# Cross-attention and a mixture of experts on one core: a new order for batch 0's preparation, attention's last batches and the first shared block

## The chip, the cores and the metric

The kernel runs on one core of one Trainium2 chip. A core has five engines that work through their own instruction queues and wait for each other on semaphores: TensorE (PE in the profile, with PEld for its weight loads), VectorE (DVE), ScalarE (ACT), GpSimd (POOL) and SyncE (SP), which here issues nearly all transfers. The metric is the device time of one execution in microseconds, lower is better.

## The reference, cut to what matters

```python
x = x + cross_attention(layernorm(x), ctx)      # x 32 x 112 x 512, ctx 32 x 375 x 512
x = x + ffn(layernorm(x))

def cross_attention(x, cond):                   # 16 heads of 32
    q = qdq(x) @ qdq(wq).T + bq                 # qdq: int8 fake quantisation of each row
    k, v = split(cond @ wkv.T + bkv)
    o = softmax(q k / sqrt(32)) v
    return qdq(o) @ qdq(wp).T + bp

def ffn(h):
    x = w_norm * rms_normalised(h)              # 3584 tokens
    probs = softmax(x @ w_router)               # 32 experts, 4 for a token, 256 slots each
    routed = sum over the 4 of prob * (silu(x @ w_gate[e]) * (x @ w_up[e])) @ w_down[e]
    shared = (silu(x @ sw_gate) * (x @ sw_up)) @ sw_down       # hidden width 1408
    return h + routed + sigmoid(x @ w_shared_gate) * shared

def qdq(w):                                     # s is the scale of a row
    s = max(max(abs(w), axis=-1) / 127, 1e-8)
    return clip(round(w / s), -127, 127) * s
```

## The kernel before

Products of float32 accuracy are made of three passes: each operand is split into a rounded high part and a low rest (high by ScalarE, low by VectorE), and `three` (its matmuls stand under line 55) multiplies high by high, high by low and low by high. So each operand costs an activation and a subtraction before PE can use it, and a product of 128 rows over 512 contraction values is 12 matmuls.

**Attention** runs one batch of 112 rows per step, as a software pipeline: step s prepares batch s+1 (`ctx`, `v`, `k`, `q` turns in two PSUM banks), attends batch s, finishes batch s-1 (tail) and routes batch s-2. `ORDER` gives each engine its order of named pieces in a step, by hand. S are the scores of four heads, M the maxima of two heads on VectorE, E the exponentials of two heads on ScalarE, T a transposition of probabilities on PE with a copy out of PSUM by ScalarE, PV the product with v. Ahead of step 0, batch 0 is prepared: wkv is turned in eight units, ctx in four, wq and wp are quantised by VectorE, and the scales of their rows are written to DRAM and read back as a broadcast (`wscale`, `scale`), because PE's output has them along its columns.

**Attention's end.** `FINAL` gives each engine's order for the last attended batch (31), the tails of 30 and 31, and the routing of 29 to 31. Pieces of the shared expert's block 0 (`HeadBlock`, 512 tokens) are put in between: G, U and D are its gate, up and down products for one of 11 column blocks, L the Silu and H the product with up (VectorE, in a high and a low part), X and W the splits of its x and weights, Wg0 for the gate weights of pair 0. A pair is two column blocks; the weights stand in a ring of two slots. `hgu0`, `hd0`, `hx`, `hgate` and `hbase` are SP's loads, `w0`, `w1` and `slots0`, `slots1` those of the first two experts, V0 to V2 and R0, R1 the splits for expert 0, and Y0 to Y3 add the head's output to the rows kept in DRAM. All named pieces of one engine are executed in the order written, so a piece that waits holds up all behind it.

**Experts** run one after the other, with the next one's weights loaded and split beside the current products. **Shared blocks 1 to 6** follow, each with 11 column blocks: gate and up products, Silu, product, down product. While block 1 runs, its weights (three loads for each of the ranges of column blocks in `RANGES`) are split, and the routed rows are picked from DRAM by GpSimd and added on VectorE (`combine`). `act_first` and `dve_first` split block 1's x and its first range from within the last expert. The first Silu of block 1 waits until all expert rows are stored (`y_stored`).

## Time and profile before

| what | us |
|---|---|
| median of 3 runs (2311.81 to 2314.97) | 2314.02 |
| profiled execution, device time | 2322.88 |
| its span from the first to the last instruction | 2321.1 |
| PE busy in the span | 2227.9 (96%) |
| VectorE, ScalarE, GpSimd busy | 1348.3, 1128.2, 732.6 |
| mean granted clock of TensorE, of full speed | 0.983 |

All times of rows are microseconds from the span's start. Busy time is the union of an engine's instructions; PE's pipelined matmuls make it look busy up to its last modelled end. "Idle before" a row is followed by what ended it. The granted clock is 1.00 for 2.4 GHz and 0.50 for 1.2 GHz. Lines (L55) are those of the kernel before.

### The profile page before, as it was taken

The page shows a single profiled execution, that of the slowest core. Times are in us where ns is not written, and L with a number is a line of the kernel's source. Part 1 is how long each engine was busy: PE and PEld are TensorE (multiplying, and loading weights), DVE is VectorE, ACT ScalarE, POOL GpSimd, SP SyncE. Part 2 cuts the span into 40 slices and gives each one's busy share as a digit, 9 for nine tenths or more (in the row PEclk, how much of TensorE's full clock was granted, in tenths as well). Part 3 has the DMA queues.
Part 4 walks back from the last instruction along what each step waited for, and adds up shares of the span by engine and source line. Part 5 has one row for each costly group of instructions (what it writes and reads, how often), then busy time and mean ns, then how long its engine had stood idle before and what let it go on. Part 6 is the DMA issues. An engine that isn't in the chain of part 4 may idle for free.

```text
span 2321.1 us, 48231 instructions
## 1 busy us (share of the span) xinstructions
PE 2227.9 (96%) x16404; PEld 1891.1 (81%) x16404; DVE 1348.3 (58%) x2889; ACT 1128.2 (49%) x2683; POOL 732.6 (32%) x836
## 2 busy tenths in 40 slices
PE   6999999999999999999968999999997999999999
PEld 4788888888888888888756799999996888888887
DVE  4466666666666656666646477677666543434434
ACT  2667667667666666676653255555553110110100
POOL 1133443443444444444404133222224311211110
PEclk9999999999999999999978999999998999999999
DMA  5111121121121121111223577677677432223121
GB/s 131 35 56 60 43 65 50 49 66 50 49 66 47 53 62 45 58 58 45 73 68 120 170 242 247 224 239 249 230 233 260 139 93 73 84 72 99 54 73 37
DMA packets 167913, 241.86 MB, mean 104 GB/s; under 512 B 53456, under 2 KB 96464, under 8 KB 167856
## 3 DMA queue, kind: packets, MB, share of 16 engines
q1 hardware_dynamic: 149680, 194.89, 26.6%
q0 software_dynamic: 18176, 46.21, 6.8%
q8 instruction: 36, 0.59, 0.1%
q14 instruction: 21, 0.17, 0.0%
HBM read 193.64 MB, written 47.41 MB: 104 GB/s over the span
## 4 chain that ended last, share of the span: by engine, by line
PE 91%; DMA 3%; DVE 2%; ACT 1%; issue 1%; POOL 1%; SPq 0%; ACTq 0%; DVEq 0%; POOLq 0%
PE prep_ps L55 36%; PE s_ps L55 21%; PE pt_ps L55 8%; PE pt_ps L1038 8%; PE tail_ps L1049 4%; PE s_ps L1029 4%; PE tail_ps L55 2%; PE prep_ps L988 2%; PE prep_ps L1013 1%; PE tail_ps L1076 1%; PE tail_ps L1066 1%; DMA ctx_in<-in_ctx_dram 1%; PE tail_ps L1055 1%; PE prep_ps L1018 1%; DMA qd_in<-in_L_ffn_sw_down_dram 1%
## 5 line engine op out<-in xcount | busy, mean ns | idle before, releaser
L55 PE MATMUL prep_ps<-wkvT,ctxT 128*125 128x512 f32 x1152 | 295.6, 406 | 5.2 <-DVE ctxT L648 3.8
L55 PE MATMUL prep_ps<-ctxT,wkvT 128*128 128x376 f32 x1536 | 294.5, 341 | 0.0
L693 DVE TENSOR_REDUCE neg_max<-s_ps 112x2 f32<-112x750 f32 x256 | 237.9, 931 | 95.2 <-PE s_ps L1029 95.2
L916 ACT ACTIVATE probs<-s_ps,neg_max 112x375 f32<-112x375 f32 x512 | 289.3, 583 | 2.9 <-DVE neg_max L693 2.9
L923 ACT ACTIVATE pT<-pt_ps 125x448 f32<-125x448 f32 x384 | 210.4, 548 | 161.7 <-PE pt_ps L1038 138.9
L55 PEld LDWEIGHTS prep_ps<-ctxT,wkvT 128*128 128x128 f32 x1536 | 258.8, 188 | 0.2
L1038 PEld LDWEIGHTS pt_ps<-ident,probs 112*125 112x125 f32 x1536 | 215.3, 190 | 52.0 <-issue 23.1
L55 PEld LDWEIGHTS prep_ps<-wkvT,ctxT 128*125 128x125 f32 x1152 | 209.3, 188 | 56.0 <-DVE ctxT L648 3.1
L1038 PE MATMUL pt_ps<-ident,probs 112*125 112x112 f32 x1536 | 239.3, 279 | 14.4 <-ACT pT L923 14.2
L1516 POOL DMA_INDIRECT picked<-expert_rows,rows x112 | 113.5, 1013 | 440.1 <-DVE total L1626 368.4
L1264 POOL DMA_INDIRECT xg<-xn_rows,slots x64 | 117.3, 1833 | 310.2 <-DMA slots<-slot_tokens 300.1
L1593 ACT ACTIVATE sact_g<-prep_ps 128x512 f32<-128x512 f32 x36 | 21.5, 597 | 287.1 <-PE prep_ps L55 267.2
L55 PE MATMUL s_ps<-sdown,shT 128*128 128x512 f32 x594 | 150.7, 399 | 9.9 <-DVE shT L1652 9.9
L678 DVE SCALAR_TENSOR_TENSOR kT<-prep_ps,bk_col,kT 128x376 fp32r<-128x376 f32 x128 | 77.3, 604 | 139.8 <-ACT kT L894 139.5
L630 POOL DMA_INDIRECT slot_tokens<-token_i,scatter_i x128 | 134.1, 1047 | 66.7 <-issue 37.8
L55 PE MATMUL s_ps<-down,hT 128*128 128x512 f32 (+1 forms) x576 | 143.4, 402 | 3.7 <-DVE hT L1366 3.7
L55 PEld LDWEIGHTS s_ps<-sdown,shT 128*128 128x128 f32 x594 | 112.6, 190 | 37.5 <-DVE shT L1652 10.7
L1648 DVE TENSOR_TENSOR sact_g<-sact_g,s_ps 128x512 f32<-128x512 f32 x36 | 24.8, 688 | 192.0 <-PE s_ps L55 187.4
L55 PEld LDWEIGHTS s_ps<-down,hT 128*128 128x128 f32 (+1 forms) x576 | 106.6, 190 | 27.2 <-DVE hT L1366 4.1
L894 ACT ACTIVATE kT<-prep_ps,bk_col 128x376 fp32r<-128x376 f32 x128 | 73.7, 576 | 102.8 <-PE prep_ps L55 102.8
L1347 DVE TENSOR_TENSOR gate<-gate_in,gate 128x1408 fp32r<-128x1408 f32 x32 | 52.0, 1626 | 121.5 <-ACT gate L1315 121.5
L1593 ACT ACTIVATE sact_g<-pt_ps 128x512 f32<-128x512 f32 x30 | 17.9, 598 | 205.0 <-PE pt_ps L55 205.0
(234 smaller groups left out, 4557.9 us busy)
## 6 DMA issues: line engine op xcount, KB each, us to landing
ctx_in<-in_ctx_dram SPq DMA_DIRECT2D x32, 750.0 KB
gate_in<-in_L_ffn_w_gate_dram SPq DMA_DIRECT2D x32, 704.0 KB, 4.6
up_in<-in_L_ffn_w_up_dram SPq DMA_DIRECT2D x32, 704.0 KB, 6.1
down_in<-in_L_ffn_w_down_dram SPq DMA_DIRECT2D x32, 512.0 KB, 7.1
expert_rows<-y SPq DMA_DIRECT2D x32, 512.0 KB, 2.8
x_in<-in_x_dram SPq DMA_DIRECT2D x32, 224.0 KB, 2.7
x_res<-in_x_dram SPq DMA_DIRECT2D x32, 224.0 KB, 2.7
base_rows<-base SPq DMA_DIRECT2D x32, 224.0 KB
```

What stands on the lines that cost most here:

```text
L55: done = nc.tensor.matmul(out, left[i], right[j], start=first and n == 0, stop=last and n == 2)
L630: pool.indirect_dma_start(dr.table[:, :], bass.IndirectOffsetOnAxis(ap=scatter_i[:, j:j + 1], axis=0), token_i[:, :], None).then_inc(scatt ...
L678: dve.scalar_tensor_tensor(out=kT[k][1][:, i, :], in0=ps[:, 0:MP], scalar=bk_col[:, i:i + 1], in1=kT[k][0][:, i, :].bitcast(F32), op0=ALU.add,
L693: dve.tensor_reduce(neg_max[:, 2 * p:2 * p + 2], s_ps[0:N, two, 0:M], axis=AX.X, op=ALU.max, negate=True).then_inc(max_ready, 1)
L894: act.activation(kT[k][0][:, i, :], ps[:, 0:MP], ACT.Identity, bias=bk_col[:, i:i + 1]).then_inc(prep_hi, 1)
L916: act.activation(probs[:, c % 2, head % HG, 0:M], s_ps[0:N, head % HG, 0:M], ACT.Exp, bias=neg_max[:, head:head + 1], accum_out=sums[k][:, ...
L923: act.activation(pT[u // KM % 2][:, u % KM, :], pt_ps[0:KP, 0:HG * N], ACT.Copy).then_inc(pt_done, 1)
L1029: last = nc.tensor.matmul(s_ps[0:N, head, 0:MP], qT[k][i][at, c, :], kT[k][j][at, c, :], start=n == 0, stop=n == 2)
L1038: last = nc.tensor.transpose(pt_ps[0:KP, j * N:(j + 1) * N], probs[:, c % 2, j, m * KP:(m + 1) * KP], ident[0:N, 0:N])
L1049: last = nc.tensor.matmul(tail_ps[j * DH:(j + 1) * DH, 0:N], v[k][:, m, head * DH:(head + 1) * DH], pT[c % 2][:, m, j * N:(j + 1) * N], st ...
L1264: pool.indirect_dma_start(self.xg[k][:, s, :], None, self.dr.xn[:, :], bass.IndirectOffsetOnAxis(ap=self.slots[k][:, s:s + 1], axis=0)).th ...
L1516: pool.indirect_dma_start(self.picked[:, i % 2, j, :], None, self.dr.y[:, :], bass.IndirectOffsetOnAxis(ap=self.rows[k][:, i, j:j + 1], ax ...
```

## The change

- *Batch 0's preparation.* wkv's second half (values) and ctx are loaded first; the first half waits for the landing of the second, wq for the first half's first part, the rows of biases for wq; wp comes behind them. PE turns the value half, then ctx, makes v1, turns the key half, goes on with v0 and k. A weight's scales are no longer sent through DRAM: VectorE multiplies the identity with them (`diagonal`), PE multiplies a block of ones with that (`scale_turned`), VectorE scales the result into the row (`scale_row`). The last three quantising steps of wp move behind step 0, the turning of wp to just before batch 0's `oqT`.
- *Attention's end.* The ring has three slots, the first of them in memory of the second expert. `hgu0` and `hd0` are issued ahead of the rest, and each later load of the head and of the first two experts waits until the one before it has landed. All orders of `FINAL` are new: the splits of pair 0 stand first on ScalarE, all G, U and D behind T8 on PE, the head's products on VectorE elsewhere among routing. `w1` and `slots1` also wait for eight down products.
- *First expert.* It starts without waiting for the head's output; its third product waits for the first part of it, its down product for all.
- *Last expert and shared block 1.* `act_first` and `dve_first` come behind all three Silu of the last expert. Five ranges of weights stand in place of four, split behind given column blocks; the combinations of blocks 0 and 1 come at other column blocks. The loops over experts run one expert ahead of the loop and three behind it.

The diff, cut to its core (removed code that only makes the DRAM trip, and pure renumbering of the third slot, are left out):

```diff
--- before.py
+++ after.py
...
-            z = Zone(nc, start, MAP_A[1]).skip(p % 2 * RING_SLOT)
+            z = Zone(nc, start + (p % 3 - 1) * RING_SLOT, MAP_A[1]) if p % 3 else Zone(nc, in_k1, MAP_K[1][1])
...
+    def load_lands(self, name):
+        p = int(name[-1]) if name[-1].isdigit() else 0
+        if name == "hx":
+            return self.x_loaded, 16
+        return (self.gu_loaded[p % 3], p // 3 * 32 + 32) if name[:3] == "hgu" else (self.d_loaded[p % 3], p // 3 * 16 + 16)
...
-            settled(sp, self.c.head_down, JS - 3)
+            settled(sp, self.c.head_down, 6)
...
-            settled(sp, self.u_full, max(j0 - 2, 0))
+            settled(sp, self.u_full, max(j0 - 4, 0))
...
+        "sync": ("hx hgate xnT@29 hgu1 hd1 hgu2 hd2 xres@31 w0 base@30 xn@30 rt@29 xnT@30 hgu3 base@31 hd3 xn@31 hgu4 "
+                 "rt@30 xnT@31 hd4 rt@31 hgu5 hd5 hbase slots0 w1 slots1 hstore").split(),
+        "tensor": ("S0@31 o@30 xnT@29 logits@29 S1@31 T0@31 T1@31 T2@31 S2@31 T3@31 PV0@31 T4@31 T5@31 S3@31 T6@31 "
+                   "PV1@31 T7@31 T8@31 G0 T9@31 oqT@30 U0 T10@31 PV2@31 G1 T11@31 wp@30 U1 PV3@31 G2 o@31 U2 pos@29 G3 "
+                   "xnT@30 D0 oqT@31 U3 wp@31 G4 logits@30 D1 U4 D2 pos@30 G5 xnT@31 U5 logits@31 G6 D3 U6 pos@31 D4 "
+                   "G7 D5 U7 D6 G8 D7 U8 G9 D8 U9 G10 D9 U10 prep0 D10").split(),
+        "vector": ("o_sums@30 M0@31 M1@31 o@30 Wg0 Wu0 o_top@30 M2@31 M3@31 o_scale@30 o_inv@30 logits@29 X0 Wd0 M4@31 "
+                   "M5@31 r_sum@29 r_probs@29 r_top@29 r_id@29 r_expert@29 r_chosen@29 r_mask@29 X1 M6@31 M7@31 X2 X3 "
+                   "o_sums@31 Wg1 Wu1 Wd1 H0 Wg2 Wu2 wp@30 x1@30 x1_stats@30 x1_mv@30 H1 h@30 Wd2 o@31 xn@30 o_top@31 "
+                   "o_scale@31 o_inv@31 p_pick@29 p_slot@29 p_valid@29 p_row@29 p_drop1@29 p_drop2@29 p_drop3@29 "
+                   "p_int@29 p_next@29 H2 wp@31 x1@31 x1_stats@31 x1_mv@31 V0 logits@30 h@31 V1 H3 r_sum@30 r_probs@30 "
+                   "r_top@30 r_id@30 r_expert@30 r_chosen@30 r_mask@30 xn@31 Wg3 p_pick@30 p_slot@30 p_valid@30 "
+                   "p_row@30 p_drop1@30 p_drop2@30 p_drop3@30 p_int@30 p_next@30 H4 Wu3 Wd3 logits@31 V2 Wg4 Wu4 "
+                   "r_sum@31 r_probs@31 r_top@31 r_id@31 r_expert@31 r_chosen@31 r_mask@31 H5 p_pick@31 p_slot@31 "
+                   "p_valid@31 p_row@31 p_drop1@31 p_drop2@31 p_drop3@31 p_int@31 p_next@31 H6 Wd4 Wg5 Wu5 H7 Wd5 H8 "
+                   "H9 H10 R0 R1 Y0 Y1 Y2 Y3").split(),
+        "scalar": ("Wg0 Wu0 E0@31 xnT@29 E1@31 Wd0 X0 T0@31 E2@31 T1@31 E3@31 T2@31 logits@29 X1 T3@31 E4@31 T4@31 "
+                   "E5@31 T5@31 PV0@31 X2 X3 T6@31 E6@31 T7@31 E7@31 T8@31 PV1@31 Wg1 Wu1 Wd1 T9@31 oqT@30 L0 T10@31 "
+                   "PV2@31 Wg2 Wu2 T11@31 L1 Wd2 PV3@31 rms@30 L2 xnT@30 oqT@31 L3 V0 V1 V2 rms@31 logits@30 Wg3 Wu3 "
+                   "L4 Wd3 xnT@31 L5 Wg4 Wu4 logits@31 L6 Wd4 L7 Wg5 Wu5 Wd5 L8 L9 L10 R0 R1").split(),
+        "gpsimd": ("x_res@30 o@30 o_int@30 x1_mv@30 base@30 rms@30 o@31 x_res@31 o_int@31 scatter@29 x1_mv@31 base@31 "
...
+        load_wkv(1)
+        load_ctx(0)
+        settled(sp, wkv_loaded[3], 16)
+        load_wkv(0)
+        load_x(0)
+        settled(sp, wkv_loaded[0], 16)
...
+        settled(sp, w_loaded[0], 16)
...
+        sp.dma_start(w_in[1][:, :, :], wp.rearrange("(r p) d -> p r d", p=P)).then_inc(w_loaded[1], 16)
...
+        head.sync(sp, "hgu0")
+        head.sync(sp, "hd0")
+        landed = []
+            if name in ("hx", "w0", "w1") or name[:2] in ("hg", "hd") and name != "hgate":
+                if landed:
+                    settled(sp, *landed.pop())
+                landed.append(experts.load_lands(int(name[1])) if name[0] == "w" else head.load_lands(name))
...
+                settled(sp, c.head_down, 8)
...
+                wait(dve, sumsq_ready, b)
...
+        def diagonal(i):
+            for r in range(DC):
+                dve.tensor_scalar(diag[i][:, r, :], ident[:, :], w_s[:, i, r:r + 1], None, ALU.mult).then_inc(diag_made, 1)
+        def scale_row(i, dst, factor):
+            dve.wait_ge(scale_full, i + 1)
+            dve.tensor_scalar(dst[:, :], s_ps[:, i, :], factor, None, ALU.mult).then_inc(scales_made, 1)
...
+        dve.wait_ge(c.ident_made, 2)
         for u in range(DC):
             wkv_low(u)
+        for name in ("ctx0", "ctx1", "ctx2", "ctx3"):
             stage(name, 0, 0)
         for u in range(DC, 2 * DC):
             wkv_low(u)
+        for name in ("LN", "ln_mv", "x_norm", "x_top", "x_scale", "x_inv"):
             stage(name, 0, 0)
+        quantise(0, "max")
         dve.wait_ge(rows_loaded, 16 * 7)
+        stage("k3", 0, 0)
+        quantise(0, "scale")
+        quantise(0, "mult")
+        stage("k2", 0, 0)
+        quantise(0, "add")
+        quantise(0, "int")
+        stage("k0", 0, 0)
+        diagonal(0)
         dve.tensor_scalar(bq_row[:, :], bq_row[:, :], DH ** -0.5, None, ALU.mult)
+        scale_row(0, wq_scale, DH ** -0.5)
+        dve.wait_ge(scales_made, 1)
         stage("q", 0, 0)
+        quantise(1, "max")
         stage("k1", 0, 0)
+        quantise(1, "scale")
+        diagonal(1)
+        scale_row(1, wp_scale, 1.0)
         stage("qT", 0, 0)
         dve.wait_ge(consts_made, 8)
+        def output_weights_quantised():
+            for part in ("mult", "add", "int"):
+                quantise(1, part)
+            dve.wait_ge(scales_made, 2)
+        steps(dve, ORDER["vector"], stage, after_step0=output_weights_quantised)
...
+        def scale_turned(i):
+            pe.wait_ge(diag_made, (i + 1) * DC)
+            nc.tensor.matmul(s_ps[:, i, :], ones_f[:, :], diag[i][:, :, :].rearrange("p r q -> p (r q)"), start=True, stop=True)\
+              .then_inc(scale_full, 1)
...
+        for u in range(DC):
+            wkv_turned(u)
         for name in ("ctx0", "ctx1", "ctx2", "ctx3"):
             stage(name, 0, 0)
+        pe.wait_ge(wkv_lo, DC)
+        stage("v1", 0, 0)
+        for u in range(DC, 2 * DC):
+            wkv_turned(u)
+        for name in ("v0", "k3", "k2", "k0", "xqT"):
+            if name == "k3":
+                pe.wait_ge(wkv_lo, 2 * DC)
             stage(name, 0, 0)
+        pe.wait_ge(zeros_made, 5)
+        scale_turned(0)
+        stage("v2", 0, 0)
         weights_turned(0, 0)
         weights_turned(0, 1)
         pe.wait_ge(wT_done, 2)
         for name in ("q", "k1", "qT"):
             stage(name, 0, 0)
+        scale_turned(1)
...
+            if name == "oqT" and isinstance(b, int) and b == 0:
+                weights_turned(1, 0)
+                weights_turned(1, 1)
...
+            first = isinstance(e, int) and e == 0
+                if first and j == 2:
+                    pe.wait_ge(self.c.head_out, 1)
+            if first:
+                pe.wait_ge(self.c.head_out, TT)
-        pe.wait_ge(self.c.head_out, TT)
...
-                if not more and j == 0:
-                    shared.act_first(act)
+            if not more:
+                shared.act_first(act)
...
-SPLIT_AT, COMBINE_AT = 5, (2, 4, 6, 8)
+SPLIT_AT, COMBINE_AT, COMBINE_HEAD_AT, COMBINE_FIRST_AT = 5, (2, 4, 6, 8), (2, 4, 5, 6), (7, 8, 9, 10)
...
-    RANGES = [(0, 1), (1, 3), (3, 7), (7, JS)]
+    RANGES = [(0, 1), (1, 3), (3, 5), (5, 8), (8, JS)]
+    SPLIT_AFTER = {0: 2, 1: 3, 3: 4}
...
+            if n is FIRST:
+                self.act_split_weights(act, range(3, 6))
-                if n is FIRST:
-                    self.act_split_weights(act, self.pieces_before(j))
+                if n is FIRST:
+                    self.act_split_weights(act, self.pieces_after(j))
...
+            else:
+                self.dve_split_weights(dve, range(3, 6))
-                if n is FIRST:
-                    self.dve_split_weights(dve, self.pieces_before(j))
-                if n is FIRST and j < TT:
-                    combine(0, 1, j)
-                elif n is FIRST and j - (TT + 2) in range(TT):
-                    combine(1, 0, j - (TT + 2))
-                elif n is not FIRST and j in COMBINE_AT:
+                if n is FIRST:
+                    self.dve_split_weights(dve, self.pieces_after(j))
+                    if j in COMBINE_HEAD_AT:
+                        combine(0, 1, COMBINE_HEAD_AT.index(j))
+                    elif j in COMBINE_FIRST_AT:
+                        combine(1, 0, COMBINE_FIRST_AT.index(j))
```

## Rows read from the trace of the kernel before

**Rows 1.** The page: its head, and PE's busy tenths in 40 equal slices.

```profile
span 2321.1 us, 48231 instructions
...
PE   6999999999999999999968999999997999999999
```

**Rows 2.** Chain of waits, 0 to 110 us: start, length, what.

```profile
3.51 18.61 DMA ctx_in<-in_ctx_dram
...
29.54 15.71 DMA weight_scales<-w_s
...
45.26 4.31 DMA wq_scale<-weight_scales
...
54.61 0.64 DVE qT L648
...
99.80 3.02 PE prep_ps L55 x12
```

**Rows 3.** Windows: length; busy (instructions) of PE, PEld, DVE, ACT, POOL; clock; DMA.

```profile
1154.00:1175.00 21.00, 6.38 (x48) 5.02 (x46) 6.48 (x11) 5.02 (x14) 7.30 (x9) 0.57 0.94 222
...
1187.00:1315.00 128.00, 113.47 (x579) 90.11 (x578) 69.19 (x155) 46.70 (x76) 31.83 (x31) 0.93 0.35 107
```

**Rows 4.** Timeline 0 to 60 us: start, length, instruction, idle before and releaser.

```profile
27.04 2.27 DVE L823 TENSOR_REDUCE w_max<-wq_in 128x4 f32<-128x2048 f32 x1
...
29.76 1.68 DVE L832 TENSOR_SCALAR wq_in<-wq_in,w_inv 128x512 f32<-128x512 f32 x4
...
32.73 1.23 DVE L838 TENSOR_SCALAR wq_int<-wq_in 128x2048 bf16<-128x2048 f32 x1
...
42.00 3.06 PE L55 MATMUL prep_ps<-wkvT,ctxT 128*125 128x512 f32 x12 [0.91 <-DVE kT L678]
...
47.58 1.07 PE L1013 MATMUL prep_ps<-wqT,xqT 128*112 128x512 bf16 x4 [1.61 <-ACT wqT L947]
```

**Rows 5.** Timeline of PE, 1143 to 1330 us.

```profile
1176.69 1.15 PE L1038 MATMUL pt_ps<-ident,probs 112*125 112x112 f32 x4 [0.78 <-ACT pT L923]
...
1187.35 4.79 PE L55 MATMUL prep_ps<-qxT,qg 128*128 128x512 f32 x12
...
1232.90 5.49 PE L55 MATMUL pt_ps<-qxT,qu 128*128 128x512 f32 x12 [3.50 <-DVE qact_g L240]
...
1260.71 5.49 PE L55 MATMUL prep_ps<-qxT,qu 128*128 128x512 f32 x12 [5.50 <-DVE qact_g L240]
...
1281.45 2.93 PE L55 MATMUL prep_ps<-qxT,qg 128*128 128x512 f32 x12
1284.22 2.96 PE L55 MATMUL s_ps<-qd,qhT 128*128 128x512 f32 x12
...
1314.73 2.93 PE L55 MATMUL prep_ps<-xgT,gate 128*128 128x256 f32 x12 [3.11 <-DVE qtotal L251]
```

**Rows 6.** Chain of waits, 1120 to 1330 us.

```profile
1156.85 16.25 DMA qd_in<-in_L_ffn_sw_down_dram
...
1174.08 0.54 ACT pT L923
...
1180.73 1.21 ACT probs L916 x4
```

**Rows 7.** DMA issues of 1153 to 1155 us: count, KB each, us to landing.

```profile
qx_in<-xn_transposed SPq DMA_DIRECT2D x1, 1024.0 KB, 12.9
...
qu_in<-in_L_ffn_sw_up_dram SPq DMA_DIRECT2D x1, 512.0 KB, 5.2
```

**Rows 8.** Timeline of PE, 1700 to 1840 us.

```profile
1749.59 4.32 PE L55 MATMUL s_ps<-down,hT 128*128 128x512 f32 x12 [3.68 <-DVE hT L1366]
...
1783.76 4.21 PE L55 MATMUL s_ps<-sdown,shT 128*128 128x512 f32 x9 [9.54 <-DVE shT L1652]
...
1788.83 2.95 PE L55 MATMUL pt_ps<-sxT,sgate 128*128 128x512 f32 x12
```

**Rows 9.** Timeline of ACT, 1700 to 1840 us.

```profile
1763.01 0.60 ACT L1593 ACTIVATE sact_g<-prep_ps 128x512 f32<-128x512 f32 x1 [5.61 <-DMA expert_rows<-y]
```

More of the change, by code:

```diff
@@ L266 @@
     FINAL = {
-        "sync": ("hgu0 hx hgu1 hd0 hd1 hgate xnT@29 hgu2 xres@31 hgu3 base@30 xn@30 w0 hd2 rt@29 xnT@30 hgu4 base@31 "
-                 "xn@31 hd3 rt@30 xnT@31 hd4 hgu5 rt@31 hd5 hbase slots0 slots1 w1 hstore").split(),
[3 rows of a table removed]
-                   "pos@31 U7 D6 G8 D7 U8 G9 D8 U9 G10 D9 U10 prep0 D10").split(),
[9 rows of a table removed]
-                   "H10 R0 R1 Y0 Y1 Y2 Y3").split(),
[3 rows of a table removed]
-                   "logits@30 Wg4 Wu4 xnT@31 Wd3 L6 logits@31 L7 Wd4 Wg5 Wu5 L8 Wd5 L9 L10 R0 R1").split(),
-        "gpsimd": ("x_res@30 o@30 o_int@30 x1_mv@30 base@30 rms@30 x_res@31 o@31 o_int@31 scatter@29 x1_mv@31 base@31 "
+        "sync": ("hx hgate xnT@29 hgu1 hd1 hgu2 hd2 xres@31 w0 base@30 xn@30 rt@29 xnT@30 hgu3 base@31 hd3 xn@31 hgu4 "
+                 "rt@30 xnT@31 hd4 rt@31 hgu5 hd5 hbase slots0 w1 slots1 hstore").split(),
[3 rows of a table added]
+                   "G7 D5 U7 D6 G8 D7 U8 G9 D8 U9 G10 D9 U10 prep0 D10").split(),
[9 rows of a table added]
+                   "H9 H10 R0 R1 Y0 Y1 Y2 Y3").split(),
[3 rows of a table added]
+                   "L4 Wd3 xnT@31 L5 Wg4 Wu4 logits@31 L6 Wd4 L7 Wg5 Wu5 Wd5 L8 L9 L10 R0 R1").split(),
+        "gpsimd": ("x_res@30 o@30 o_int@30 x1_mv@30 base@30 rms@30 o@31 x_res@31 o_int@31 scatter@29 x1_mv@31 base@31 "
                    "rms@31 scatter@30 scatter@31 gather0 gather1").split(),
@@ L367, in attention @@
     no_tokens = sb("no_tokens", [P, SLOTS // P], I32)
+    ones_f, diag = sb("ones_f", [P, P]), [sb(f"diag{i}", [P, DC, P]) for i in range(2)]
     ident, s_ps, prep_ps, pt_ps, tail_ps = c.ident, c.s_ps, c.prep_ps, c.pt_ps, c.tail_ps
@@ L497, in store, with load_wkv @@
                 sp.dma_start(dr.rows[rows, :], row_i[:, :]).then_inc(route_stored, 16)
-        def scale(i, w, dst):
-            with nc.allow_non_contiguous_dma(reason="one word of each partition, once"):
-                settled(sp, quant_step[i], 2)
-                sp.dma_start(dr.wscale[i].rearrange("(r p) -> p r", p=P), w_s[:, i, :]).then_inc(scales_stored, 16)
-            settled(sp, scales_stored, i * 16 + 16)
-            sp.dma_start(dst[:, :], dr.wscale[i].partition_broadcast(P)).then_inc(scales_loaded[i], 16)
-        for half in range(2):
+        def load_wkv(half):
             for part in range(2):
@@ L1103, in in_turn @@
         def in_turn(name, b, k):
+            if name == "oqT" and isinstance(b, int) and b == 0:
+                output_weights_turned()
             if name in TAIL_BANK:
@@ L1123, in tensor, with wkv_turned @@
         pe.wait_ge(c.ident_made, 2)
-        for u in range(2 * DC):
-            w, half = u % DC, u // DC
+        def wkv_turned(u):
+            w, half = u % DC, 1 - u // DC
             if w % 2 == 0:
@@ L1218, in run, with load_lands @@
     def run(self, eng, step):
-        with eng.Fori(0, (E - 2) // 2) as i:
-            for k in range(2):
-                step(i * 2 + k, k, i)
+        step(0, 0, 0)
+        with eng.Fori(0, (E - 4) // 2) as i:
+            for k in (1, 0):
+                step(i * 2 + (2 - k), k, i + (1 - k))
+        step(E - 3, 1, (E - 4) // 2)
         step(E - 2, 0, (E - 2) // 2)
         step(E - 1, 1, (E - 2) // 2)
+    def load_lands(self, k):
+        return self.w_loaded[k], 16 * self.W_PARTS
     def load(self, sp, e, k, n):
@@ L1256, in sync @@
         shared.load_lists(sp, 1, 0)
-        shared.load_weights(sp, (2, 3))
+        shared.load_weights(sp, (2, 3, 4))
         store(E - 1)
@@ L1366, in step @@
                 dve.tensor_tensor(lo, full, hi.bitcast(F32), ALU.subtract).then_inc(self.h_ready, 1)
-                if not more and j == 0:
-                    shared.dve_first(dve)
+            if not more:
+                shared.dve_first(dve)
             if more:
```

81 lines of the change are left out of this document (34 added, 47 removed), and 15 rows, old and new, of the table FINAL.

## Prediction

> **What bounds the kernel now.** I read the slices of the page first [rows 1]: TensorE (PE) is busy at nine tenths or more in 36 of 40, and the others are the first, the 21st, 22nd and 31st. So what is not matmul counts only where PE runs dry, and there are three such places. The first is batch 0's preparation: the chain of waits holds ctx's landing and then one round trip of a weight's scales through DRAM, 15.7 + 4.3 us [rows 2]. The second is attention's end, from 1154 to the first expert at 1314.7: the windows show PE busy 6.4 of 21 us at a granted clock of 0.57, then 113.5 of 128 us [rows 3]. The third is the seam between the experts and shared block 1, where PE's rows show two waits, 3.7 and 9.5 us [rows 8]. The diff touches exactly these three. The loops between stay the same but for a wait of o's scaling on the previous batch's square sum; that sum is a step older than its user, so I cost it at nothing. If it ever waited, it would delay o's quantisation, on a queue that has idle time.
>
> **Part 1, batch 0 (S).** Removed: both trips of scales through DRAM. Added per weight: four small multiplications on VectorE (DVE) that put the scales on a diagonal, a 128x512 float32 matmul against ones, one scaling out of PSUM on DVE. Moved: wkv's value half and ctx are loaded ahead of everything; the other half, wq, the rows and wp follow one another; the last three quantising steps of wp go behind step 0.
> The part ends with qT's low half on DVE, at 55.25 [rows 2]. Forward: ctx competes with 1 MB instead of 5, so I take it in at about 9 us instead of 22.1, v1 at 14, for 3.7 us (12 matmuls take 3.02 in the row at full pace [rows 2], twice that at half; the first do). The key half of wkv is turned behind it; four low parts on DVE 0.86 apart end at 22.1, and LN to the inverse is 3.5 us of short rows: 25.6. Then all hangs on DVE: wq's quantisation, 27.04 to 33.96 before, 6.9 us [rows 4]; three k parts of 0.6; the diagonal, 0.75 (bounds: four rows as long as the four multiplications over 512 columns in between there, 1.7 in all, and a quarter of that); bias row 0.4; matmul 0.9; scaling 0.55: 36.9. The matmul has no row. Below it is one of v1's, 0.25 (12 in 3.02 [rows 2]), above it three at half pace, 1.3; I take 0.9, between. The Trainium skill (FP8 and Floating Point Precision, TensorE Precision Notes) says that a true float32 product takes four passes through the array; by that row it would be 1.0, and the sum 0.1 us more per weight.
> From v2's start to q's end took 6.65 (42.00 to 48.65 [rows 4]): 36.0 to 42.7. Then DVE has q 0.7, wp's maximum 2.3, k1 0.6, scale 0.35, diagonal 0.75, matmul 0.9, scaling 0.55, qT 0.6: 49.5, which is 5.8 earlier. Against it: PE now idles about 4 us ahead of the first scale matmul, and after idling of 3.5 us a group ran at half pace elsewhere [rows 5], so v2 costs 2.6 us more and its edge 0.4: 3 us back. And DVE starts step 1 with 4.1 us of wp's quantisation. Before, PE stood at that seam for wp's turned weights, and its next product came at 99.80 [rows 2]; now DVE's ctx parts set it, by the same rows 1.5 us later, while the turning only moves into step 1. S: -1 us. Bounds -6 (no half clock) and +4 (the rows of biases, which k needs, late by some 5 us).
>
> **Part 2, attention's end (F).** Before, ScalarE (ACT) took E0, E1 and xnT and then stood at Wd0: the chain shows 16.3 us for qd's landing [rows 6], it was the fifth load. T0's copy came at 1174.1, and PE had nothing behind it. Now pair 0 comes first and each later load waits for the landing of the one before. Pair 0 can't leave earlier than before (1153.5, behind the store of xn); its second half, issued at 1154.3, landed after 5.2 [rows 7]: 1159.5. ACT now waits for that at its first entry. E0 starts behind two splits of 1.0 at 1161.5, not at 1156.4: a new wait of 5 us, behind which E0, xnT and all of S1 to T8 queue. It takes the place of the longer one. E0 1.2 (a pair of exponentials [rows 6]), xnT 0.5, E1 1.2, Wd0 1.0, X0 0.6 go on at once, while PE does logits, S1 and T0 at half clock: T0 starts at 1166.3. Nine turns T0 to T8 go round PE and ACT at 1.93 each (0.78 idle + 1.15 [rows 5]), 17.4, and S2, S3 and exponentials stand partly in between, 1.7: G0 starts at 1185.4, against 1187.35 [rows 5].
> From there PE has 22 gate/up groups of 2.77 (1281.45 to 1284.22), 11 down groups of 2.8 [rows 5] and, an estimate from the same forms at full pace, 9.1 us of attention's remains and turned rows: 100.8. Before, G0 to the first expert took 127.4 [rows 5]: U groups waited 3.5 and 5.5 for DVE products that were queued behind routing, each then at 5.49 instead of 2.8; and the expert waited 3.1 for the head's total [rows 5]. I walked H1 to H10 of the new order against the U groups ahead of them: DVE is behind by 0.7 at U4 and 1.6 at U6, else ahead. So 100.8 + 2.7 (G0 at half pace) + 2.3 + 1.2 (D10 behind H10, as before) + 3.0 (allowance for DVE and GpSimd rows that stretch beside each other) = 110: experts begin at 1295.4, 19.3 earlier. The first expert no longer waits for the head's total, so its first product starts without the half pace (2.73 where later ones take 1.4 [rows 5]; two of them), 2.7 more. F: -22. Bounds -27 (no allowance, and the turns alone) and -8 (first rival and a little more). The third ring slot lies in the second expert's weights, so w1 now waits for D7, 1272 by this walk, and lands some 10 us later, 11 ahead of its split. w0 lands at about 1218 in the series, and ACT comes to V0 at 1219.7: tight.
>
> **Part 3, the seam (H).** Before, the last expert's second and third Silu stood behind the split of block 1's x: PE waited 3.68 and went on at half pace to 1753.9, where block 1 began [rows 8]. Now both Silu come first; the down part runs through to 1748.7, and column block 0's split gate and up are there at 1749.7, 4 earlier. The first Silu waits until the last expert's rows are in DRAM, 1763.0 before [rows 9]. The copies are ready 4 us sooner, but nine loads instead of six are issued ahead of their store: I take 1759 to 1761. PE then waits 1 to 2 us ahead of D0. The big loss, 9.54 at D1 and a slow group behind it [rows 8], came from DVE doing a combination and 6.8 us of weight splits before H1. Now H1 follows 3.5 us of splits and no combination; it ends near 1767, and PE comes to D1 at 1770. A column block takes 2 x 2.77 + 2.8 = 8.34 [rows 5]; DVE's 1.9 + 3.1 + at most 2.5 fits under it where the combinations now stand. Before, 69.7 us of PE work were left at 1788.83 [rows 8]: end 1858.5. Now 1749.7 + 11 x 8.34 + 2.5 = 1844. H: -14; bounds -16 and -7 (store as late as before, and half pace behind that wait).
>
> **Sum.** -1 - 22 - 14 = -37. The profiled execution took 2322.9 us (span 2321.1 [rows 1]), 0.4% above the median of 2314.0; I take the 37 off the median: **2277 us**.
>
> **Rivals.**
> - *Loads of the head late (F halved).* All of them stand in one queue with attention's last stores; if w0 or hgu3 lands 5 to 10 us late, ACT stands at V0 or Wg3 with rms, logits and the Silu behind it, and PE runs dry and slow. For it: w0's margin of 2 us. Against: qu landed in 5.2 us with more beside it. F is then -10: 2289.
> - *The last expert's store decides block 1.* Same landing at 1763: H is -7, in all 2284. For it: nine loads ahead of it.
> - *The series is slower than the work.* qx and qd took 12.9 [rows 7] and 16 us [rows 6]. There are twelve links from hx to hd5, w1 is the thirteenth. At 16 us each w1 lands at 1155 + 13 x 16 = 1363, the first expert's first Silu stands behind it, and its start is worth 1360: F +43, in all 2342. It decides against the change from about 14 us a link. Against: those rows had five loads in flight, here there is one. The Trainium skill (DMA: Bandwidth & Descriptors, Anatomy of one DMA) says that every DMA pays a fixed cost of about 2 us, mostly for its completion, which a series can't share; an estimate by its fit is 4.4 us for 1 MB, and by it no link comes near that price.
> - *No change.* The gains come back as waits further on, such as experts that load too slowly. Against: the rows named above are waits of PE itself, and behind them its queue is full.
>
> **How the numbers follow.** The forecast 0.68, late loads 0.13, late store 0.11, slow series 0.04, no change 0.04. The first three are faster: faster by over 0.2% (4.6 us, about what a measurement here can tell) 0.92, within it 0.04, slower 0.04. The terms' bounds add to -49 and -11; all three at one end together is unlikely, so the range is -50 to -19, 2264 to 2295: it takes in both milder rivals and leaves out some 2 in 10.
>
> **What would show it.** After: v1 near 14 us, qT's end between 49 and 53; the last batch's E0 some 5 us behind its S0, T0's copy 6 us earlier than before, G0 about 2; no wait over 2 us and no half clock on PE from there to the experts; first expert groups at 1.4; in block 1 a wait of 1 to 2 us ahead of D0 and none at D1. The prediction is wrong if ACT waits for a load after its first entry, or if head products stand behind routing on DVE again.

## The result and the profile after

The changed kernel takes 2297.72 us (median of 4, 2296.41 to 2298.02), the one before 2313.18 beside it: ratio 0.9929, interval 0.9915 to 0.9944. That is 15.5 us less where 37 were forecast, and 2.7 us beyond the end of the stated range. The sign was right, the size was not.

The page's head and the slices of TensorE (PE) in the kernel after:

```profile
span 2296.2 us, 48199 instructions
...
PE   6899999999999999999989999999998999999999
```

Against [rows 1] the 21st slice rose from 6 to 8, the 22nd from 8 to 9 and the 31st from 7 to 8, and the second fell from 9 to 8. So two of the three places where PE ran dry got better, and the first one worse. How much, the same products in both traces tell. PE's timeline after, from the first step to shared block 2 (start, length, what, idle before and who ended it):

```profile
62.11 5.45 PE L55 MATMUL prep_ps<-wkvT,ctxT 128*125 128x512 f32 x12 [1.25 <-DVE ctxT L668]
...
100.44 0.54 PE L1034 MATMUL prep_ps<-ident,ctx_in 125*128 125x125 f32 x3 [3.12 <-DVE ctxT L668]
...
103.34 5.45 PE L55 MATMUL prep_ps<-wkvT,ctxT 128*125 128x512 f32 x12 [1.31 <-DVE ctxT L668]
...
124.29 0.62 PE L1167 MATMUL pt_ps<-identb,wp_int 128*128 128x128 bf16 x8 [0.69 <-ACT pT L960]
...
126.99 0.36 PE L1107 MATMUL tail_ps<-identb,oq 112*128 112x112 bf16 x4 [1.63 <-issue]
...
1164.08 0.78 PE L1075 MATMUL s_ps<-kT,qT 32*112 32x376 f32 x12 [0.63 <-issue]
...
1194.32 4.67 PE L55 MATMUL prep_ps<-qxT,qg 128*128 128x512 f32 x12
...
1254.72 3.07 PE L55 MATMUL prep_ps<-qxT,qu 128*128 128x512 f32 x12 [1.20 <-DVE qact_g L247]
...
1301.77 1.59 PE L55 MATMUL prep_ps<-xgT,gate 128*128 128x256 f32 x12
...
1733.96 3.03 PE L55 MATMUL prep_ps<-sxT,sgate 128*128 128x512 f32 x12 [1.13 <-DVE sup L1686]
...
1751.37 3.68 PE L55 MATMUL s_ps<-sdown,shT 128*128 128x512 f32 x9 [6.09 <-DVE shT L1729]
...
1833.58 2.91 PE L55 MATMUL prep_ps<-sxT,sgate 128*128 128x512 f32 x12
```

Each part is a distance between two rows of this kind: S from the span's start to the last batch's first scores (1164.08 here, 1154.64 before), F from there to the first expert's down product (1311.01; 1326.88 before), H from the last expert's first product (1720.06; 1735.93) to block 2 (1833.58; 1858.46). Between the parts the two traces agree within 0.1 us. The fourth column is against a second profiled execution of the kernel before, the last is the median of the kernel after less that of a kernel that leaves the part out (both below).

| part | forecast (bounds) | trace after less before | less second before | by medians |
|---|---|---|---|---|
| S, batch 0 | -1 (-6 to +4) | +9.4 | +12.4 | +13.2 |
| F, attention's end | -22 (-27 to -8) | -25.3 | -21.3 | -22.5 |
| H, seam to block 1 | -14 (-16 to -7) | -9.0 | -9.5 | -8.6 |
| sum | -37 | -24.9 | -18.4 | -17.9 |

The last column crosses two rounds of measurement, in which the kernel before itself had medians of 2313.18 and 2315.39. By the ratios to the kernel before of each round the three are +13.9, -20.6 and -6.9, in all -13.6, with 15.5 measured; so a part is known to about 2 us.

The windows of the kernel after (length; busy time of PE, PEld, DVE, ACT, POOL; granted clock of full speed, DMA share, GB/s) show where PE still runs at the lower of its two levels, 1.2 GHz: for most of the last batch's turns, and for part of the first steps.

```profile
54.64:104.00 49.36, 41.79 (x332) 33.01 (x331) 24.52 (x41) 25.57 (x69) 5.29 (x7) 0.85 0.08 26
...
1164.08:1194.32 30.24, 20.14 (x148) 15.50 (x149) 16.86 (x32) 19.07 (x52) 8.33 (x8) 0.55 0.72 202
1194.32:1301.77 107.45, 103.84 (x516) 83.16 (x516) 62.49 (x137) 40.25 (x61) 32.34 (x31) 0.98 0.41 113
```

From the head's first gate product to the first expert PE is now busy 103.8 of 107.5 us at 0.98, where it was 113.5 of 128 at 0.93 [rows 3]. F came near the forecast, H as in the second rival, and S is outside its bounds on the losing side. The chain of waits after, at S and at H (start, length, what), shows the late pieces:

```profile
1.87 12.20 DMA ctx_in<-in_ctx_dram
...
18.91 5.23 PE prep_ps L55 x12
...
56.74 0.54 DVE qT L668
...
95.72 1.59 DVE wp_in L853 x4
97.33 1.24 DVE wp_in L856
...
1734.23 3.28 SPq L1544
1737.56 11.16 DMA expert_rows<-y
```

In S, ctx lands at 14.1, not 9; and between steps 0 and 1 the chain goes over wp's quantisation on VectorE (DVE), which the change had put there. In H it goes over SP issuing the last of nine loads, 3.3 us for one, and then the landing of the last expert's rows, for which ScalarE (ACT) stands ahead of its first Silu:

```profile
1748.81 0.60 ACT L1668 ACTIVATE sact_g<-prep_ps 128x512 f32<-128x512 f32 x1 [12.29 <-DMA expert_rows<-y]
```

### The profile page after: what moved, and what is told of

Same layout as the page of the kernel before. It is cut to its first block, busy times and chain, and to the rows that moved or that the text cites. A ratio compares the mean times of both kernels' runs of the same rounds, so it can differ in the third digit from the quotient of the medians.

```text
span 2296.2 us, 48199 instructions
## 1 busy us (share of the span) xinstructions
PE 2226.0 (97%) x16408; PEld 1888.1 (82%) x16408; DVE 1353.6 (59%) x2901; ACT 1126.0 (49%) x2684; POOL 742.1 (32%) x837
## 4 chain that ended last, share of the span: by engine, by line
PE 94%; DVE 2%; DMA 2%; ACT 1%; SPq 1%; issue 1%; POOL 0%; ACTq 0%; DVEq 0%; POOLq 0%
PE prep_ps L55 37%; PE s_ps L55 21%; PE pt_ps L1084 8%; PE pt_ps L55 8%; PE s_ps L1075 4%; PE tail_ps L1095 4%; PE tail_ps L55 2%; PE prep_ps L1034 2%; PE prep_ps L1059 1%; PE tail_ps L1122 1%; PE tail_ps L1112 1%; PE tail_ps L1101 1%; PE prep_ps L1064 1%; ACT xnT L975 1%; PE tail_ps L1350 1%
## 5 line engine op out<-in xcount | busy, mean ns | idle before, releaser
L55 PE MATMUL prep_ps<-wkvT,ctxT 128*125 128x512 f32 x1152 | 300.7, 411 | 4.2 <-DVE ctxT L668 3.8
L1335 POOL DMA_INDIRECT xg<-xn_rows,slots x64 | 126.9, 1983 | 304.1 <-DMA slots<-slot_tokens 274.0
L1668 ACT ACTIVATE sact_g<-pt_ps 128x512 f32<-128x512 f32 x30 | 17.9, 597 | 210.7 <-PE pt_ps L55 210.7
```

The source lines that it names most:

```text
L55: done = nc.tensor.matmul(out, left[i], right[j], start=first and n == 0, stop=last and n == 2)
L1335: pool.indirect_dma_start(self.xg[k][:, s, :], None, self.dr.xn[:, :], bass.IndirectOffsetOnAxis(ap=self.slots[k][:, s:s + 1], axis=0)).th ...
```

## The experiments

Fourteen runs followed. Where nothing else is said, an edit is made to the kernel after, and medians are set beside its 2297.72. The ratio is always to the kernel before, measured beside that run; the kernel after has 0.9929 [0.9915, 0.9944], and a run whose interval overlaps this one is not told apart from it by time. The diffs are cut to their core; in those of the runs with wp early, the old places of moved lines are left out.

**The kernel before, profiled again.**

> The kernel before, unchanged, for a second profile. The two traces differ by 24.9 us over the span (batch 0 up to the first scores of the last batch +9.4, from there to the first expert -25.3, last expert to shared block 2 -9.0, rest 0), the medians by 15.5 only, since the first profiled execution was 9 us above its own median. Theory A: that execution had one long stretch of its own, most likely around the late load of the first down weights at attention's end; then this profile comes at 2312 to 2316 with the stretch from the last batch's first scores to the first expert 6 to 10 us shorter than 160.1 and all else as it was. Theory B: the excess belongs to executions that are profiled; then it comes again near 2322 with the same stretch lengths.

2316.3 us. PE's timeline of it:

```profile
89.64 0.62 PE L1119 MATMUL pt_ps<-identb,wp_int 128*128 128x128 bf16 x8
...
92.34 0.51 PE L988 MATMUL prep_ps<-ident,ctx_in 125*128 125x125 f32 x3 [1.62 <-issue]
...
96.90 3.02 PE L55 MATMUL prep_ps<-wkvT,ctxT 128*125 128x512 f32 x12 [1.30 <-DVE ctxT L648]
...
1151.69 0.78 PE L1029 MATMUL s_ps<-kT,qT 32*112 32x376 f32 x12 [0.63 <-issue]
...
1169.26 1.15 PE L1038 MATMUL pt_ps<-ident,probs 112*125 112x112 f32 x4 [10.17 <-ACT pT L923]
```

Neither theory in full. The first execution was longer in two places: 2.9 us up to batch 2's v product (99.80 in [rows 2]), and 4.0 in F, where T1 waited 12.08 us instead of 10.17 and some groups fell to half pace; in H it was 0.5 shorter. The loop between is the same within 0.1. So 6.5 us of the row on which the forecast's sum rests were that execution's own, and S, read against it, looks too cheap.

**One part left out at a time.** Each is the kernel after with one part of the diff undone.

> The kernel after with batch 0's preparation of the kernel before (loads, scales by way of DRAM, turning of wp behind step 0). Theory A, by the two traces: the new preparation costs 9.7 us, so this one runs at 2288 (ratio to before 0.989) and its v1 of batch 2 begins near 99.8. Rival, the forecast: the new preparation is worth about 1 us, so 2298.5 (0.9935).

2284.52, ratio 0.9869 [0.9854, 0.9884]: batch 0's new preparation costs 13.2 us, even more than the traces said. Batch 2's v product, behind the seam of steps 0 and 1, stands at full pace again:

```profile
98.15 3.02 PE L55 MATMUL prep_ps<-wkvT,ctxT 128*125 128x512 f32 x12 [1.31 <-DVE ctxT L665]
```

> The kernel after with attention's end (orders, ring of two slots, loads not in series, first expert) of the kernel before. Theory A, the trace's account: the new end is worth 25 us, so 2323 (1.004). Rival: it is worth only what the medians leave for it, 15.5 + 9.7 - 9.0 = 16 us, so 2314 (1.000).

2320.24 (10 runs from 2314.51 to 2321.85), ratio 1.0018 [1.0009, 1.0028]: the new end is worth 22.5, and 22.5 in the traces too. The old waits are back in PE's timeline, as in [rows 5]:

```profile
1235.20 5.49 PE L55 MATMUL pt_ps<-qxT,qu 128*128 128x512 f32 x12 [3.52 <-DVE qact_g L239]
...
1262.74 5.44 PE L55 MATMUL prep_ps<-qxT,qu 128*128 128x512 f32 x12 [5.50 <-DVE qact_g L239]
...
1316.57 2.92 PE L55 MATMUL prep_ps<-xgT,gate 128*128 128x256 f32 x12 [3.11 <-DVE qtotal L250]
```

> The kernel after with the seam to shared block 1 of the kernel before. Theory A, by the traces: the new seam is worth 9 us, so 2306.7 (0.997). Rival, the forecast: 14 us, so 2311.7 (0.9994); then something of the gain would be given back elsewhere.

2306.29, ratio 0.9959 [0.9946, 0.9973]: the seam is worth 8.6, near the 9.0 and 9.5 of the traces.

**Where S loses: wp put off.** VectorE quantises wp while it waits for batch 0's q product, PE makes wp's scale product ahead of q's, and turns wp behind step 0 as before the change, with ScalarE's copies there too.

```diff
         scale_row(0, wq_scale, DH ** -0.5)
+        quantise(1, "max")
+        quantise(1, "scale")
+        diagonal(1)
+        quantise(1, "mult")
+        scale_row(1, wp_scale, 1.0)
...
         stage("q", 0, 0)
+        quantise(1, "add")
         stage("k1", 0, 0)
         stage("qT", 0, 0)
+        quantise(1, "int")
...
-        steps(pe, ORDER["tensor"], in_turn, loop_entered)
+        steps(pe, ORDER["tensor"], in_turn, loop_entered, output_weights_turned)
```

> The kernel after, but VectorE quantises wp before step 0 again (four of five steps while it would wait for batch 0's q product, the last behind qT), and PE turns wp behind step 0 again; loads and scales made on chip stay. Theory A: of the 12 us that the new preparation loses against the second profile of before, the turned weights inside step 1 cost 3.5, the slow group behind the seam of steps 0 and 1 costs 2.4 and the longer seam 2.2, all because wp's quantisation was put off; and qT comes 3.5 us sooner as wp's maximum no longer stands in front of it. Then: no product at half pace behind the seam, its start near 98, and in all 2286 to 2289 (0.988 to 0.990). Rival: the loss lies in the loads and in the scales' new way (ctx late, PE idle ahead of the scale products); then no more than 4 us come back: 2294 (0.9915).

2285.95, ratio 0.9875 [0.9858, 0.9893]: 11.8 us less. PE's timeline of it:

```profile
59.64 4.32 PE L55 MATMUL prep_ps<-wkvT,ctxT 128*125 128x512 f32 x12 [1.25 <-DVE ctxT L668]
...
91.22 0.62 PE L1161 MATMUL pt_ps<-identb,wp_int 128*128 128x128 bf16 x8
...
98.48 3.02 PE L55 MATMUL prep_ps<-wkvT,ctxT 128*125 128x512 f32 x12 [1.31 <-DVE ctxT L668]
```

The turns of wp stand at the seam again, and the group behind it is back at 3.02. With the loads and the on-chip scales of the change kept, that is nearly all of S's loss. The time is not told apart from that without the new preparation (2284.52): with wp back in its place, the new loads and scales are worth about nothing, though the 20 us of trips [rows 2] are gone. In the trace of the kernel after, set against the second profile of before, the loss was made up of 4.2 us up to batch 1's v product, 2.2 from there to batch 2's, 2.4 for the group at half pace and 3.5 for the turns inside step 1. The first of these differs between executions: in the seven profiles with this preparation it is 1.4 to 4.5. The slow group is in all seven (4.95 to 5.46).

**Where S loses: ctx late.** First the key half of wkv waits for ctx; then ctx is loaded alone, ahead of everything; then ctx is loaded in two pieces.

```diff
         load_ctx(0)
-        settled(sp, wkv_loaded[3], 16)
+        settled(sp, ctx_loaded, 16)
         load_wkv(0)
```

> The kernel after, but the load of wkv's key half waits for the landing of ctx, not of the value half. Theory A: ctx landed at 14.1 us and not at the forecast 9 because the key half's 1 MB shared the queues with it from 5.9 us on; then it lands near 10, v1 starts near 15, qT's low part ends near 53 and all comes out 4 us shorter: 2293.5 (0.9915). Rival: ctx is limited by its own transfer beside the value half, or what follows waits for the key half instead; then 2297 to 2300 (0.993 to 0.994).

2295.87, ratio 0.9916 [0.9900, 0.9932], which overlaps. PE's timeline has ctx's landing, 2.3 us sooner, and no more:

```profile
11.86 1.40 PE L1034 MATMUL prep_ps<-ident,ctx_in 125*128 125x125 f32 x6 [3.72 <-DMA ctx_in<-in_ctx_dram]
```

```diff
-        load_wkv(1)
         load_ctx(0)
-        settled(sp, wkv_loaded[3], 16)
+        settled(sp, ctx_loaded, 16)
+        load_wkv(1)
+        settled(sp, wkv_loaded[3], 16)
```

> The kernel after, but ctx of batch 0 is loaded alone ahead of everything, the value half of wkv after its landing: what does its transfer take by itself? With value and key half beside it ctx took 12.2 us from its issue, with the value half alone 10.0. If sharing is all that makes it long, it takes 4 to 5 us here (750 KB at the 150 to 200 KB per us that later loads show); if it is slow by itself, 8 or more. The whole should be slower than the kernel after by some us, as the value half comes later.

2300.09, one run. ctx takes 8.1 us by itself. Its DMA view from 0 to 10 us, 40 slices: tenths of all 16 engines busy, and GB/s:

```profile
DMA  0000000430142333333333333333333332000001
GB/s 0 0 0 0 0 0 0 57 57 33 66 115 106 123 123 123 131 131 131 139 123 123 123 123 131 131 131 139 123 123 123 123 131 82 8 0 0 0 0 4
```

With nothing beside it the load keeps three tenths of the engines busy and moves 123 GB/s. The trace of before showed the same for the load of a later ctx, in the window from 62 to 95 us:

```profile
DMA  0000000000000001743833333300000000000000
GB/s 20 0 0 0 0 0 0 0 20 0 0 0 0 0 10 17 209 107 124 295 114 122 122 124 134 132 17 0 0 0 0 0 0 0 0 0 0 20 0 0
```

ctx has 125 partitions. The Trainium skill (DMA: Bandwidth & Descriptors, Why a DMA increments its semaphore by 16 and not by 1) says that a DMA runs on the largest number of engines, up to 16, that divides the slowest dimension of both sides. For 125 that is 5 of 16, a share of 0.31; the trace agrees with its 0.30. So the last of the three loads batch 0's ctx as 112 partitions and 13.

```diff
+                sp.dma_start(ctx_in[0:112, :, :], src[0:112]).then_inc(ctx_loaded, 16)
+                sp.dma_start(ctx_in[112:KP, :, :], src[112:KP]).then_inc(ctx_rest, 16)
```

> The kernel after, but ctx of batch 0 comes in two loads, of its first 112 partitions and of the other 13. Theory A: one load of 125 partitions keeps only 5 of the 16 DMA engines busy (their share was 0.30 while it ran alone), so it is the load's shape that made ctx late; in two loads it lands right behind the value half, near 9, as forecast, v1 starts near 14 instead of 18.9, and some 4 us are saved: 2293.5 (0.991). Rival: ctx is slow at the start of the program whatever its shape; then it lands at 13 to 14 again and the time stays at 2297.7 (0.993).

2295.58, ratio 0.9909 [0.9893, 0.9926]. The engines are busy at eight tenths and more until it has landed, in the view of the first 14 us, and PE turns it at 11.07:

```profile
DMA  0000017799999999999998899999999999941147
```

```profile
11.07 1.33 PE L1041 MATMUL prep_ps<-ident,ctx_in 125*128 125x125 f32 x6 [2.97 <-DMA ctx_in<-in_ctx_dram]
```

The shape explains 3.1 of the 5.1 us. At 11 the load shares full engines with both halves of wkv, so the forecast's 9 was out of reach in this order of loads. The interval of the time overlaps that of the kernel after; in the trace qT's low part ends at 53.82, not 57.28. That ctx's late landing costs time is so in the chain of waits; by the times of these runs it is not shown.

**H: the store behind nine loads.**

```diff
-        shared.load_weights(sp, (2, 3, 4))
+        shared.load_weights(sp, (2, 3))
         store(E - 1)
+        shared.load_weights(sp, (4,))
```

> The kernel after, but the last expert's rows are stored ahead of the loads of the fifth range of shared weights, not behind them. Theory A: block 1's wait of 6.1 us ahead of its first down product is the landing of that store, which was issued at 1737.6, 3.9 us after its rows were ready, and took 11.2 us behind nine loads; issued near 1734 it lands near 1743, PE waits under 1 us and runs at full pace: 7 us less, 2290.7 (0.990). Rival: the landing is set by what the queues still hold, not by the issue; then it stays within 2 us of 1748 and 2296 or more results.

2289.93, ratio 0.9893 [0.9875, 0.9911]: 7.8 less, and H is 7.7 shorter in the trace. The store's issue, ScalarE's first Silu behind its landing, and PE's D0, which follows U1 without a wait:

```profile
1734.94 0.36 SPq L1313 DMA_DIRECT2D expert_rows<-y  x1
```

```profile
1743.47 0.60 ACT L1669 ACTIVATE sact_g<-prep_ps 128x512 f32<-128x512 f32 x1 [5.69 <-DMA expert_rows<-y]
```

```profile
1743.58 2.94 PE L55 MATMUL prep_ps<-sxT,sup 128*128 128x512 f32 x12
1746.36 2.26 PE L55 MATMUL s_ps<-sdown,shT 128*128 128x512 f32 x9
```

**F: three of its steps.** Pair 0 ahead of the loop's last five entries on SP:

```diff
+        head.sync(sp, "hgu0")
+        head.sync(sp, "hd0")
         for name, b in (("xres", B - 2), ("xnT", B - 4), ("rt", B - 4), ("base", B - 3), ("xn", B - 3)):
             store(name, b)
-        head.sync(sp, "hgu0")
-        head.sync(sp, "hd0")
```

> The kernel after, but the loads of pair 0 are issued ahead of the last five stores and loads of attention's loop, some 6 us earlier. Theory A, the forecast's new wait: ScalarE stood 5.1 us for pair 0 ahead of its first exponentials of the last batch, and all turns of that batch queue behind it; then the wait is gone, the first gate product of the head comes 4 to 5 us sooner after the last batch's first scores (25.5 instead of 30.2), and 4 us are saved in all: 2293.7 (0.9915). Rival: the last turns wait for something else as well (VectorE's maxima, the store of rows that now lands later); then 0 to 1 us: 2297 (0.993).

2294.26, ratio 0.9919 [0.9902, 0.9935], which overlaps; in the trace F is 5.2 shorter. ScalarE's timeline, after and then here:

```profile
1168.87 1.06 ACT L228 ACTIVATE qg<-qg_in 128x1024 fp32r<-128x1024 f32 x1 [5.09 <-DMA qu_in<-in_L_ffn_sw_up_dram]
```

```profile
1164.31 1.06 ACT L228 ACTIVATE qg<-qg_in 128x1024 fp32r<-128x1024 f32 x1
```

```diff
-                if landed:
-                    settled(sp, *landed.pop())
```

> The kernel after, but the loads of the head and of the first two experts don't wait for the landing of the one before (the ring's own waits stay). Theory A, the forecast's: the gain at attention's end comes from pair 0 being issued first and from the new orders, and the series by itself is worth little once pair 0 has left; the time stays within 3 us of 2297.7. Rival: the series is what keeps each load on time; without it hx and pairs 1 and 2 are in flight at once, hx lands 5 to 10 us later than its 12.3, ScalarE stands at the first split of x ahead of the copy of the first turn, and 2303 or more results.

2298.57, ratio 0.9929 [0.9915, 0.9943]: no difference in time. In the trace F is 2.5 longer behind an S that is 4.6 shorter. So the other edits of F carry the gain, or nearly all of it.

```diff
+        pe.wait_ge(self.c.head_out, TT)
         self.run(pe, step)
```

> The kernel after, but the first expert waits for the whole head output before its first product, as before the change. Theory A, the forecast's terms: PE waits some 3 us for the head's total and starts the expert at half pace, 2.7 more: 2303.5 (0.9954), first expert product 3 us later and 12 us from it to the down product instead of 9.2. Rival: the head's total is ready sooner in the new order, and nothing changes (0.993).

2300.59 (2295.96 to 2305.91), ratio 0.9941 [0.9926, 0.9956], which overlaps; the trace, of the fastest of the six executions, has the wait, and F 3.4 longer:

```profile
1300.00 1.68 PE L55 MATMUL prep_ps<-xgT,gate 128*128 128x256 f32 x12 [2.82 <-DVE qtotal L258]
```

The wait is there, the half pace behind it is not: 1.68 at a granted clock of 1.00, where the group took 2.93 at 0.50, behind 3.11 us, before [rows 5]. What the slower executions did here is not shown.

**All together.** wp early, the key half behind ctx, the store ahead of the fifth range, pair 0 earlier, and on VectorE one more:

```diff
-        for u in range(DC, 2 * DC):
-            wkv_low(u)
         for name in ("LN", "ln_mv", "x_norm", "x_top", "x_scale", "x_inv"):
             stage(name, 0, 0)
         quantise(0, "max")
+        for u in range(DC, 2 * DC):
+            wkv_low(u)
+        quantise(0, "scale")
+        quantise(0, "mult")
         dve.wait_ge(rows_loaded, 16 * 7)
         stage("k3", 0, 0)
-        quantise(0, "scale")
-        quantise(0, "mult")
```

> The kernel after with the four single changes together (wp quantised and turned early again, key half behind ctx, last rows stored ahead of the fifth range, pair 0 issued earlier), and with one more: VectorE normalises batch 0's x and takes wq's maximum while it waits for the key half's turns, and wq's scale and product ahead of its first k part. Theory A, each loss has its own place and they add: 11.8 + 1.9 + 7.8 + 3.5 = 25 us below the kernel after, 2272.7, and the earlier normalising moves the first scale product some 4 us forward and takes PE's 3.4 us of idling ahead of it away, in all 2268 (0.980). Rival: the parts cover each other, above all in batch 0, where the loads of the rows or wp are late next; then 2275 or more (0.983).

2268.41 (2267.26 to 2271.76), ratio 0.9805 [0.9790, 0.9819], 29 us under the kernel after and 48 under the kernel before beside it. The four single gains are 25.0 of the 29 (11.8, 1.9, 7.8 and 3.5); the rest is put down to VectorE's edit, which did not run alone. From the trace of the kernel after to this one S is 18.3 shorter, F 5.0 and H 7.7. PE's timeline:

```profile
53.35 3.02 PE L55 MATMUL prep_ps<-wkvT,ctxT 128*125 128x512 f32 x12 [1.25 <-DVE ctxT L668]
...
90.89 3.03 PE L55 MATMUL prep_ps<-wkvT,ctxT 128*125 128x512 f32 x12 [1.30 <-DVE ctxT L668]
...
1145.78 0.78 PE L1071 MATMUL s_ps<-kT,qT 32*112 32x376 f32 x12 [0.63 <-issue]
...
1278.45 1.58 PE L55 MATMUL prep_ps<-xgT,gate 128*128 128x256 f32 x12
...
1802.92 2.91 PE L55 MATMUL prep_ps<-sxT,sgate 128*128 128x512 f32 x12
```

> The kernel called best with the same split of batch 0's ctx. There the chain runs from ctx's landing at 11.8 over the key half's and wq's loads to VectorE's maximum of wq at 21.8. Theory A: with ctx at 8 to 9 each of these comes 3 us sooner, and 2265.5 results (0.979). Rival: the rows of biases or the value half's product then set the pace; 2267 or more.

The same with the two loads of ctx shown above: 2269.03, ratio 0.9798 [0.9782, 0.9813]: no difference from the one above. The last batch's scores came 3.4 us sooner, and F gave it back, since ScalarE then stood for x of the head block ahead of T0's copy, in its timeline:

```profile
1152.85 0.63 ACT L222 ACTIVATE qxT<-qx_in 128x512 fp32r<-128x512 f32 x1 [3.98 <-DMA qx_in<-xn_transposed]
```

## Why the prediction was wrong

**S, the step that failed.** "-1, bounds -6 and +4" is measured as +13.2 by the medians, and as +9.4 over the execution that the forecast was set against. Three of its terms missed, all to the same side, together by 11.0 us.
- *"I take it in at about 9 us."* ctx landed at 14.1. The 9 was the old 22.1 scaled by the bytes beside it, and ctx's own transfer was never costed. It takes 8.1 us alone, and a window of the old trace showed that rate. From ctx to qT the walk was near: 57.28 measured, against 49.5 + 3 for the half pace + 5.1 for ctx, which makes 57.6. The single matmul of a scale took 1.70 for the 0.9 taken, with PE at half pace around it.
- *"DVE's ctx parts set it, by the same rows 1.5 us later."* From batch 1's to batch 2's v product it was 1.5 longer than in the first profile, as forecast, and 2.2 longer than in the second. But PE idled 3.1, 0.5 and 1.3 us there and came back at half pace (granted clock 0.50): 5.45 for 3.02, 2.4 more. That price was charged at v2 and not here, though the mechanism was the same.
- *"The turning only moves into step 1."* Costed at nothing. In step 1 PE has no gap for it: the turns, the wait ahead of them and the 1.63 us behind them (PE's rows from 124.29 to 126.99) cost 3.5. Nor did the seam that they left get shorter. In the second profile of before the turns and the wait behind them stood there for 2.7 us (89.64 to 92.34); in their place came wp's quantisation on VectorE, ahead of ctx's parts.

How much of S each execution shows differs: with this preparation the last batch's first scores came at 1159.0 to 1164.7 in seven profiles, 7.3 to 13.0 behind the second profile of before. All of it lies beyond the bound of +4.

**F was right in mechanism, and its size in part by luck.** ScalarE's new wait for pair 0 was 5.09 (5 forecast), T0's copy came 13.5 us behind the last batch's first scores (19.4 before; 6 sooner forecast), the first gate product 30.2 behind them (30.8 forecast), the waits ahead of U products fell from 3.5 and 5.5 to 1.2, and the first expert began 137.7 us behind the scores (140.8 forecast). The allowance of 3 us was not needed: the walk was 3.1 too long, and the execution that it was set against 4.0 longer in F than the second one, which is why -22 agrees with the medians. One sign of being wrong that the prediction named did come: ScalarE waited for a load behind its first entry.

```profile
1176.99 0.63 ACT L222 ACTIVATE qxT<-qx_in 128x512 fp32r<-128x512 f32 x1 [2.52 <-DMA qx_in<-xn_transposed]
```

It kept T0's copy about 1 us behind its turn. The series made no difference in time, so the slow-series rival falls: pieces of 512 KB landed 4.2 to 5.4 us after their issue by their medians, the slowest 11.8. The one link of 1 MB, qx, took 12.3 beside pair 0's loads. The prediction's estimate of 4.4 by the fit of the Trainium skill (DMA: Bandwidth & Descriptors, Anatomy of one DMA) was far off there: that fit is given for transfers that GpSimd issues, these are issued by SP, and the measurement decides.

**H was the second rival, given 0.11.** Block 1 began 3.9 sooner (4 forecast), and the wait of 9.5 at D1 is gone, as forecast. But the first Silu, which waits for the last rows' landing, came 28.8 us behind the last expert's first product, where 23 to 25 were forecast and 27.1 had been measured before [rows 8, 9]. "Nine loads instead of six are issued ahead of their store" stood in the walk, and yet it took 2 to 4 us off the landing. PE waits 6.1 us ahead of D0 and loses 1.4 more in pace. The step that failed is that the store follows its copies: SP stood up to 3.3 us in one issue and came to it 3.9 us late, and the landing then took 11.2 us, where it was 8.4 before. With the store ahead of the fifth range it is issued as soon as the copies are done, lands in 8.5, and the first Silu comes 22.2 behind the last expert's first product.

**The baseline.** The sum was set against one execution that was 6.5 us longer than the next one of the same kernel, and subtracted from the median without asking which of its rows were long.

## What to carry to other kernels

Cost a load by its own rate in a window where it runs alone, before any thought of what shares the queues with it. When work is moved, price it where it goes, and look at what the change puts into the place that it leaves: here the turns cost 3.5 us in a full step, and the seam that they left was filled by other work. A store that others wait for goes ahead of every load that can come later.

## What the runs showed of the hardware

- A load of 125 partitions kept 0.30 of the DMA engines busy, 123 GB/s; weights of 128 partitions ran at a share of 0.9 and more with 330 to 390 GB/s (in the first 10 us of the kernel after).
- Of nine loads in a row SP issued five in 0.5 to 0.7 us each, but stood 1.9 us in the first and 1.2, 2.6 and 3.3 in the last three, with the DMA engines at nine tenths. In the kernel before, the last two of six took 1.7 and 2.5. What stands behind them on SP is late by that.
- A product behind 2.82 us of idling ran at full pace (1.68), one behind 3.11 at half (2.93), one behind 6.09 took 3.68 instead of 2.25. The idling just ahead does not decide it alone: batch 1's v product, behind 1.25 to 1.31 us of it in seven profiles with the same code up to there, took 3.0 in four and 4.9 to 5.5 in three. What does was not tried.
- Batch 0's preparation differs between executions: with the same code qT's low part ended at 57.3 to 57.6 in four profiles and at 55.7 to 55.8 in three.
